# Two attention blocks on one core: warm-ups, one wait and one bank changed in the opening

## The chip, the core and the metric

The kernel runs on one core of a Trainium2 chip. The core has a matrix engine (TensorE, "PE" in the profile; "PEld" is its load of the stationary operand), VectorE ("DVE"), ScalarE ("ACT"), GpSimd ("POOL") and SyncE ("SP", which here only issues DMAs). Each engine works through its own list in order; between engines there are only semaphores. The metric is the time of one execution on the device in microseconds (us); less is better.

## What is computed

Two layers run one after the other on two images of 256 channels and 32 x 32 = 1024 positions, everything in float32. Both layers have the same form:

```
x = x + attention_layer(group_norm(x))       # layer 0, then layer 1
group_norm: 32 groups of 8 channels, eps 1e-5, no scale and no shift
attention_layer(y):                          # l = 1024 positions, 8 heads of 32 channels
    q, k, v = 1x1 convolutions of y, with bias
    attn    = softmax(q^T k / sqrt(32))      # 1024 x 1024 for each head and image
    out     = attn v
    return 1x1 convolution of out, with bias
```

## The kernel before

The work is four iterations `i` (layer 0 image 0, layer 0 image 1, layer 1 image 0, layer 1 image 1) of eight heads `h`, so 32 heads, and each head has 8 chunks `c` of 128 keys in two halves `u` of 512 queries: 16 steps. In each step PE computes a transposed score block (`score`, L934, into the bank `score_t`), ACT takes its exponential into `probs` (L622), PE multiplies chunks by the values (`times_values`, L977, into the bank `acc[h % 2]`), and POOL adds chunks up for the softmax denominator (`psums`, L518), which PE sums over partitions (`denominators`, L994).

The exponential needs the maximum of each query first. So ahead of its use each head has a second set of 16 score blocks, "pieces": `score_for_max` (PE, L951) writes one of three banks `score_q`, and DVE reduces it (`reduce_piece`, L679). After 16 pieces `finish_max` (L687) folds them, PE transposes the result (`transpose_max`, L961) into a bank named by `max_bank`, ACT copies it out (`evac_max`, L565), and SP sends it as a row into the stack of queries (`shift`, L388), where the score matmul subtracts it. In the first head the pieces of the next head run faster than one per step (`FIRST_PACE`), to get ahead.

Matmuls are made of float32r parts: a value is split into a high part and a remainder, and the products hi*hi, hi*lo and lo*hi are added. For the scores the parts are stacked on the partition axis: `load` (SP, L381) copies, for one head, three 128 KB parts into a slot of `q_stack` and three into a slot of `k_stack`; `slot_in[slot]` counts them. For head 0 two of the six are sent by ACT (`first_keys`, L592). For the projections ACT writes the high part (`evac`, L554) and DVE the remainder (`split`, L798).

All lists are written out by hand; tables such as `EARLY_AT` say at which (head, chunk, half) a step stands. The opening, ahead of `body(0)`, is in each engine's list:

- SP: loads of x, of two constant tables and of the weights; then `load` for heads 0, 1 and 2; then `shift` for head 0; then the loop, with `load` of head 3 first.
- DVE: memset of `ones`, statistics (`bn`), the norm's small steps, the normed input and its remainder (`v_next` L780, `xn_lo` L789, in four pairs, with two remainders of weights, L878, behind the first `v_next`), four `split`s, then the reductions of head 0 and five pieces of head 1, with the splits of tiles 8 and 9 behind the second and the fourth of these.
- ACT: high parts of the weights (`high_weights`, L603, behind a wait for the weights), the normed high part (`xn_hi`, L576), the evacuations of the projection.
- PE: the two averages of the norm (`norm_mean` L1074, `norm_variance` L1081), nine warm-up matmuls on `gavg` whose result is not used (L1059; each is two matmul instructions of 128 columns), 10 projection tiles (L1005; a query or key tile is 6 matmuls of 512 columns), and between them the pieces of head 0 and the bias products (L1065). Behind its 16th piece stands the transpose of its maxima, then five pieces of head 1, then `body(0)`.

In `body(0)`, projection tiles 10 and 11 of the same image are computed in the bank `misc` during head 0 (`LATE_AT`). `misc` is one bank, so each user waits for the one before: the variable `prev` holds the semaphore and count of the last reader. The transpose of the maxima of head 1 goes into `misc` too (`i == 0 and h <= 1` in `max_bank`); it stands at chunk 5 of head 0 (`FIRST_TRANSPOSE_AT`), behind tile 11, and waits for tile 11's split.

Of the kernel before, what the change touches and what calls it, by code (L numbers as in the profile page):

```python
# [31 lines left out]
P = 128  # L32
LAYERS, IMAGES, C, T = 2, 2, 256, 1024
HEADS, D = 8, 32
# [18 lines left out]
LOADS = 6  # L53
# [54 lines left out]
FIRST_TRANSPOSE_AT = 5  # L108
DEN_AT, TRANSPOSE_AT, EVAC_MAX_AT, INVERT_AT, NORMALIZE_AT = 3, 2, (2, 1), [(4, 0), (5, 0)], (5, 1)
HIGH_OUT_AT, LOW_OUT_AT = (6, 0), (6, 1)  # L110
WARM_UP = 9
LAST_ORDER = [0, 2, 1, 3]
EARLY_PIECE, EARLY_PIECE_AT = 0, (HEADS - 1, 2)
EVAC_PIECE = 2
# [29 lines left out]
def attention_blocks(nc, x, w, bias, group_avg, ident, out):  # L144
# [3 lines left out]
    with ExitStack() as ctx:  # L148
        def sb(name, shape, dt=F32):
            return ctx.enter_context(nc.sbuf_tensor(name, shape, dt))  # L150
# [4 lines left out]
        def sem(name):  # L155
            return ctx.enter_context(nc.semaphore(name))
# [9 lines left out]
        gavg = sb("gavg", [P, P])  # L166
        idn = sb("idn", [P, P])
        ones = sb("ones", [P, D])
        qk = sb("qk", [P, 4, T])
        qk_hi = sb("qk_hi", [P, 4, T], F32R)  # L170
        q_stack = sb("q_stack", [P, SLOTS, T], F32R)
# [29 lines left out]
        score_t = [bank(f"score_t{u}") for u in range(HALVES)]  # L201
        score_q = [bank(f"score_q{r}") for r in range(MAXBANKS)]
        acc = [bank(f"acc{p}") for p in range(2)]
# [5 lines left out]
        const_in = sem("const_in")  # L209
        ident_in = sem("ident_in")  # L210
        const_set = sem("const_set")
        power_set = sem("power_set")
        gn_step = sem("gn_step")
        gn_root = sem("gn_root")
# [6 lines left out]
        v_evac = sem("v_evac")  # L221
        split_done = sem("split_done")
# [10 lines left out]
        slot_in = [sem(f"slot_in{s}") for s in range(SLOTS)]  # L233
# [5 lines left out]
        max_evac = sem("max_evac")  # L239
# [38 lines left out]
        def max_bank(i, h):  # L278


            if i == 0 and h <= 1:
                return misc[0:CHUNKS, 0:P]
            return acc[h % 2][0:CHUNKS, TQ:TQ + P]

# [60 lines left out]
        def _(sp):  # L345
# [17 lines left out]
            def load(i, h):  # L363

                slot = h % SLOTS
                g, rows = head_rows(h)

                halves = [splits_until(2 * g + part) for part in range(2)]
                counts = [(score_mm, UNITS * (HEADS * i + h - SLOTS + 1)),
                          *((qk_evac, 8 * i + half) for half in halves), *((split_done, 8 * i + half) for half in halves)]  # L370
                wait(sp, *counts[0])
                for stack, tile, rows_of in ((q_stack, 2 * g, {0: qk_hi, 1: qk_hi, 2: qk}),
                                             (k_stack, 2 * g + 1, {0: qk_hi, 2: qk_hi, 1: qk})):
                    wait(sp, *counts[1 + tile % 2])
                    for j, part in rows_of.items():
                        if part is qk:
                            wait(sp, *counts[3 + tile % 2])
                        elif i == 0 and h == 0 and stack is k_stack:

                            continue  # L380
                        sp.dma_start(stack[D * j:D * j + D, slot, :].bitcast(F32),  # L381
                                     part[rows, tile, :].bitcast(F32)).then_inc(slot_in[slot], 16)

            def shift(i, h):


                sp.wait_ge(max_evac, HEADS * i + h + 1)
                sp.dma_start(q_stack[SHIFT:SHIFT + 1, h % SLOTS, :].bitcast(F32).rearrange("o (c p) -> o c p", p=P),  # L388
                             neg_max_t[:, h % 2, :]).then_inc(shift_in[h % 2], 16)
# [51 lines left out]

            for h in range(3):
                load(0, h)
            shift(0, 0)

            sp.wait_ge(w_split, len(COLUMN_GROUPS))
# [94 lines left out]
        def _(act):  # L541
# [64 lines left out]
            def body(i):  # L606
                first, last = i == 0, i == ITERS - 1
                for h in range(HEADS):
                    n = HEADS * i + h
                    for c in range(CHUNKS):  # L610
                        for u in range(HALVES):
# [23 lines left out]
                            if (c, u) == ((FIRST_TRANSPOSE_AT, 1) if first and h == 0 else EVAC_MAX_AT):  # L635
                                if h + 1 < HEADS:
                                    evac_max(i, h + 1)
                                elif not last:
                                    evac_max(i + 1, 0)

            act.wait_ge(const_in, 16 * 2)
            high_weights(0, 0)
            for layer, group in COLUMN_GROUPS[:-1]:
# [27 lines left out]
        def _(dve):  # L671
# [129 lines left out]
            def body(i):  # L801
                first, last, img = i == 0, i == ITERS - 1, (i + 1) % IMAGES
                for h in range(HEADS):
                    for c in range(CHUNKS):
                        for u in range(HALVES):
# [50 lines left out]
                            if no_maxima(i, h) and u == 1:  # L856
                                if 1 <= c <= sums_of(h, last):
                                    add_probs(h, c)

            nc.vector.memset(ones[:, :], 1.0).then_inc(const_set, 1)  # L860


# [54 lines left out]
        def _(pe):  # L917
# [37 lines left out]
            def transpose_max(i, h, prev):  # L955
                m = HEADS * i + h

                pe.wait_ge(max_done, m + 1)
                if prev:
                    pe.wait_ge(*prev)  # L960
                nc.tensor.transpose(max_bank(i, h), neg_max[:, h % 2, :], idn[:, :]).then_inc(max_tr, 1)  # L961
# [91 lines left out]
                if part == 1:  # L1053
                    mm.then_inc(out_mm, 1)

            def warm_up():

                for n in range(WARM_UP):
                    nc.tensor.matmul(acc[0][:, 0:P], gavg[:, :], gavg[:, :], start=True, stop=True)  # L1059

            def bias_through(layer, k):

# [6 lines left out]
            def norm_mean(i, prev):  # L1069

                pe.wait_ge(gn_step, GN_STEPS * i + 6)
                if prev:
                    pe.wait_ge(*prev)
                nc.tensor.matmul(misc[:, HALF // 2:HALF // 2 + CT], gavg[:, :], mv[:, :, 0], start=True, stop=True).then_inc(gn_mean_mm, 1)  # L1074

            def norm_variance(i, prev):

                pe.wait_ge(gn_step, GN_STEPS * i + 10)
                if prev:
                    pe.wait_ge(*prev)  # L1080
                nc.tensor.matmul(misc[:, HALF // 2 + CT:HALF // 2 + 2 * CT], gavg[:, :], g_second[:, :], start=True,  # L1081
                                 stop=True).then_inc(gn_var_mm, 1)
# [8 lines left out]
            def body(i):  # L1091
# [3 lines left out]
                prev = (max_evac, 1) if first else (split_done, 8 * i + 6)  # L1095
                for h in range(HEADS):
                    for c in range(CHUNKS):
# [14 lines left out]
                                    score(i, h + 1, 0, u)  # L1112
                        if c == (FIRST_TRANSPOSE_AT if first and h == 0 else TRANSPOSE_AT):
                            if first and h == 0:
                                transpose_max(i, 1, prev)
                                prev = (max_evac, 2)
                            elif h + 1 < HEADS:
                                transpose_max(i, h + 1, None)
                            elif not last:
                                transpose_max(i + 1, 0, None)  # L1120
# [45 lines left out]
                                        prev = proj_read(i + 1, k)  # L1166


            pe.wait_ge(const_in, 16 * 2)
            norm_mean(0, None)  # L1170
            norm_variance(0, None)
            warm_up()
            for k in range(EARLY - len(FIRST_PROJECT_AT) // 2):
                for part in range(2):
                    project(0, k, part, 0, proj_read(0, bank_before(k)) if k >= 4 else None, prologue=True)
            for n in range(UNITS + AHEAD):
                if n == UNITS:

                    pe.wait_ge(ident_in, 16)
                    transpose_max(0, 0, (bias_done, 1))  # L1180
                score_for_max(0, n // UNITS, n % UNITS)
                for k in [k for k, at in enumerate(FIRST_BIAS_AT) if at == n]:
                    if k == 0:

                        pe.wait_ge(w_in[1], 16 * CT)
                        pe.wait_ge(gn_step, GN_STEPS)
                    bias_through(k // CT, k % CT)
                for j in [j for j, at in enumerate(FIRST_PROJECT_AT) if at == n]:
                    k = EARLY - len(FIRST_PROJECT_AT) // 2 + j // 2
                    project(0, k, j % 2, 0, proj_read(0, bank_before(k)), prologue=True)  # L1190
# [59 lines left out]
```

## Time and profile before

| | before |
|---|---|
| time, median of 3 runs | 590.22 us (589.75 to 590.71) |
| the profiled execution's own time | 587.47 us |
| its span in the trace | 585.7 us |
| busy: PE, DVE, POOL, ACT | 94%, 79%, 81%, 59% of the span |
| mean granted clock of PE | 0.99 of full speed |

The time counts the whole execution; the span is the stretch from the first to the last record, 1.8 us less. The rows further down come from this one execution. "PEclk" there is the clock granted to PE as a share of 2.4 GHz, so that 0.50 is 1.2 GHz; an idle time has behind it, after an arrow, what ended it. A row of the chain of waits says what held the end of the kernel at that point.

### The profile page before, as it was taken

The numbers are of one execution on the slowest core, as the hardware profiler recorded it, in microseconds if no ns is written. First come the engines' busy times: TensorE is split into PE (matmuls) and PEld (weight loads), VectorE is DVE, ScalarE is ACT, GpSimd is POOL, SyncE is SP. The second block draws the span as 40 slices with busy tenths as digits, with TensorE's granted clock in tenths as the row PEclk, the third lists the DMA queues.
The fourth block names the chain that finished last, engine by engine and source line by source line (L and its number), as shares of the span: only waits on it lengthen the run. The fifth ranks groups of instructions, "written<-read, shape, count | busy, mean of one in ns | idle before, by whom it ended". The sixth has DMA issues, their size and how long they took to land.

```text
span 585.7 us, 11188 instructions
## 1 busy us (share of the span) xinstructions
PE 551.1 (94%) x4130; PEld 338.9 (58%) x4130; DVE 461.1 (79%) x796; ACT 345.5 (59%) x667; POOL 473.0 (81%) x231
## 2 busy tenths in 40 slices
PE   3988999999999999999999999899999999999996
PEld 3755544566766565466666566456665556555454
DVE  4497797678788898769778888788777788887786
ACT  4415465756666555766666645775666555665772
POOL 3505788979999998989999999889899999989700
PEclk9998998999999999999999999999999999999999
DMA  7440222223332332333313333331223432333002
GB/s 296 99 97 21 56 55 53 47 67 72 73 73 81 84 74 55 72 74 73 70 42 86 95 73 73 73 73 33 56 60 99 120 72 55 78 92 85 19 20 91
DMA packets 23302, 43.74 MB, mean 75 GB/s; under 512 B 5840, under 2 KB 14288, under 8 KB 23248
## 3 DMA queue, kind: packets, MB, share of 16 engines
q1 hardware_dynamic: 23152, 42.76, 29.5%
q8 instruction: 33, 0.54, 0.4%
q10 hardware_dynamic: 96, 0.26, 0.2%
q14 instruction: 21, 0.17, 0.1%
HBM read 4.33 MB, written 2.10 MB: 11 GB/s over the span
## 4 chain that ended last, share of the span: by engine, by line
PE 75%; DVE 15%; ACT 4%; issue 3%; DMA 2%; POOL 0%; SPq 0%; DVEq 0%; ACTq 0%
PE score_q L951 20%; PE acc L977 19%; PE score_t L934 16%; PE misc L1005 11%; DVE max_part L679 7%; DVE rden L699 5%; PE acc L994 4%; ACT probs L622 2%; DVE qk L798 1%; PE acc L1005 1%; DMA probs<-in_w 1%; ACT xn_hi L576 1%; DVE acc L707 1%; PE score_t L1005 1%; PE score_q L934 1%
## 5 line engine op out<-in xcount | busy, mean ns | idle before, releaser
L679 DVE TENSOR_REDUCE max_part<-score_q 128x1 f32<-128x512 f32 x512 | 329.1, 677 | 101.0 <-PE score_q L951 100.3
L622 ACT ACTIVATE probs<-score_t 128x512 f32<-128x512 f32 x496 | 280.1, 598 | 195.8 <-PE score_t L934 190.7
L518 POOL TENSOR_TENSOR psums<-psums,probs 128x1024 f32<-128x1024 f32 x154 | 367.2, 2385 | 20.8 <-ACT probs L622 0.7
L951 PE MATMUL score_q<-k_stack,q_stack 96*128 96x512 f32 x512 | 219.7, 434 | 11.6 <-DVE max_part L679 9.4
L934 PE MATMUL score_t<-q_stack,k_stack 97*128 97x512 f32 x496 | 202.6, 410 | 5.3 <-ACT probs L622 5.2
L951 PEld LDWEIGHTS score_q<-k_stack,q_stack 96*128 96x128 f32 x512 | 96.8, 190 | 88.8 <-issue 36.2
L977 PE MATMUL acc<-probs,v_now 128*32 128x256 f32 x2048 | 138.1, 387 | 0.0
L934 PEld LDWEIGHTS score_t<-q_stack,k_stack 97*128 97x128 f32 x496 | 94.5, 191 | 38.9 <-ACT probs L622 25.6
L518 POOL TENSOR_TENSOR psums<-probs 128x1024 f32<-128x1024 f32 x30 | 71.6, 2386 | 38.7 <-ACT probs L622 36.1
L977 PEld LDWEIGHTS acc<-probs,v_now 128*32 128x32 f32 x2048 | 53.7, 109 | 64.1 <-issue 37.6
L699 DVE RECIPROCAL rden<-acc 128x128 f32<-128x128 f32 x62 | 58.5, 946 | 1.8 <-PE acc L994 1.8
L537 POOL TENSOR_TENSOR xs<-probs,xs 128x512 f32<-128x512 f32 x1 | 1.3, 1277 | 28.1 <-ACT probs L666 28.1
L1005 PE MATMUL misc<-xn_hi,ws_hi 128*128 128x512 f32 x52 | 21.9, 421 | 0.1
L798 DVE SCALAR_TENSOR_TENSOR qk<-misc,bs,qk_hi 128x512 f32<-128x512 f32 x26 | 19.4, 747 | 2.3 <-ACT qk_hi L554 2.1
L1005 PE MATMUL misc<-xn_hi,ws_lo 128*128 128x512 f32 x52 | 21.0, 403 | 0.0
L1005 PE MATMUL misc<-xn_lo,ws_hi 128*128 128x512 f32 x52 | 20.9, 403 | 0.0
L994 PE MATMUL acc<-psums,ones 128*32 128x256 f32 x248 | 19.1, 380 | 0.5 <-POOL psums L518 0.4
L492 POOL TENSOR_TENSOR ws_lo<-probs,ws_hi 128x256 fp32r<-128x256 f32 (+1 forms) x8 | 8.9, 1150 | 11.3 <-DVE xn_lo L789 7.4
L554 ACT ACTIVATE qk_hi<-misc,bs 128x512 fp32r<-128x512 f32 x26 | 17.7, 682 | 0.0
L503 POOL TENSOR_TENSOR xn_lo<-v_next,xn_hi 128x512 fp32r<-128x512 f32 x12 | 15.4, 1282 | 0.0
L1005 PE MATMUL misc<-attn,ws_hi 128*128 128x512 f32 x48 | 15.3, 400 | 0.0
L994 PE MATMUL acc<-probs,ones 128*32 128x256 f32 x216 | 15.1, 379 | 0.0
(134 smaller groups left out, 405.6 us busy)
## 6 DMA issues: line engine op xcount, KB each, us to landing
q_stack<-qk_hi SPq DMA_DIRECT2D x64, 128.0 KB, 2.3
k_stack<-qk_hi SPq DMA_DIRECT2D x62, 128.0 KB, 2.4
attn<-head_out SPq DMA_DIRECT2D x124, 64.0 KB, 2.0
q_stack<-qk SPq DMA_DIRECT2D x32, 128.0 KB, 2.4
k_stack<-qk SPq DMA_DIRECT2D x32, 128.0 KB, 2.4
v_now<-v_next SPq DMA_DIRECT2D x6, 512.0 KB, 3.1
xs<-in_x SPq DMA_DIRECT2D x4, 512.0 KB, 6.0
probs<-in_w SPq DMA_DIRECT2D x4, 512.0 KB, 5.9
```

Of the source, the lines that this page charges most:

```text
L503: nc.gpsimd.tensor_tensor(xn_lo[:, t, cols], whole_norm(t, u), xn_hi[:, t, cols].bitcast(F32), ALU.subtract).then_inc(xn_split, 1)
L518: nc.gpsimd.tensor_tensor(total, probs[:, 0, :] if a == 1 else total, probs[:, a, :], ALU.add).then_inc(sum_done, 1)
L554: nc.scalar.activation(qk_hi[:, tile, HALF * u:HALF * u + HALF], proj_bank(k, prologue)[:, :], ACT.Identity, bias=proj_bias(tile, layer)). ...
L622: nc.scalar.activation(probs[:, c, HALF * u:HALF * u + HALF], score_bank(i, h, c, u)[:, :], ACT.Exp, scale=SCALE).then_inc(exp_done, 1)
L679: nc.vector.tensor_reduce(max_part[:, h % 2, k:k + 1], score_q[(UNITS * h + k) % MAXBANKS][:, :], AX_X, ALU.max, negate=True).then_inc(max ...
L699: nc.vector.reciprocal(rden[:, cols], where[:, TQ:2 * TQ][:, cols]).then_inc(rden_done, 1)
L798: nc.vector.scalar_tensor_tensor(qk[:, tile, cols], proj_bank(k, prologue)[:, :], proj_bias(tile, layer), qk_hi[:, tile, cols].bitcast(F32 ...
L934: nc.tensor.matmul(score_bank(i, h, c, u)[:, :], k_stack[0:SHIFT + 1, slot, P * c:P * c + P], q_stack[0:SHIFT + 1, slot, HALF * u:HALF * u ...
L951: nc.tensor.matmul(score_q[g % MAXBANKS][:, :], q_stack[0:PARTS, slot, P * c:P * c + P], k_stack[0:PARTS, slot, HALF * u:HALF * u + HALF], ...
L977: mm = nc.tensor.matmul(acc[h % 2][D * j:D * j + D, 0:TQ], v_now[:, c, D * h:D * h + D], probs[:, c, TQ * j:TQ * j + TQ], start=(c == 0), ...
L994: mm = nc.tensor.matmul(where[D * j:D * j + D, TQ:2 * TQ], ones[:, :], part[:, TQ * j:TQ * j + TQ], start=(c == order[0]), stop=(c == orde ...
L1005: mm = nc.tensor.matmul(where, still, moving, start=start and n == 0, stop=stop and n == len(pairs) - 1)
```

## The change

1. DVE fills a new tile `warm` with ones as its very first instruction. PE waits for that alone and runs 13 warm-up matmuls on it ahead of `norm_mean`, one more ahead of `norm_variance`, and nine, as before, after it; all use `warm` in place of `gavg`.
2. ACT's first instruction is a copy of 128 x 32 elements of `warm`, which is not used; it stands ahead of the wait for the weights.
3. SP waits, after `load` of head 0, until all six parts of it have arrived, and only then goes on to head 1.
4. PE runs further warm-ups, into the bank `score_t[1]`, ahead of three pieces (`FILLS`): 8 ahead of the transpose of head 0's maxima, 2 ahead of head 1's fourth piece and 5 ahead of its fifth.
5. The maxima of head 1 of the first iteration are transposed into `acc[1]`, as those of all later heads are. The transpose waits for the sixth split, not for `prev`, and `prev` is no longer moved by it.

```diff
-WARM_UP = 9
+FIRST_WARM_UP, WARM_UP = 13, 9
+FILLS = {16: 8, 19: 2, 20: 5}
...
-            if i == 0 and h <= 1:
+            if i == 0 and h == 0:
                 return misc[0:CHUNKS, 0:P]
             return acc[h % 2][0:CHUNKS, TQ:TQ + P]
...
             for h in range(3):
                 load(0, h)
+                if h == 0:
+                    sp.wait_ge(slot_in[0], 16 * LOADS)
             shift(0, 0)
...
+            act.wait_ge(warm_set, 1)
+            nc.scalar.copy(first_act[:, :], warm[:, 0:D])
             act.wait_ge(const_in, 16 * 2)
             high_weights(0, 0)
...
+            nc.vector.memset(warm[:, :], 1.0).then_inc(warm_set, 1)
             nc.vector.memset(ones[:, :], 1.0).then_inc(const_set, 1)
...
-            def warm_up():
-                for n in range(WARM_UP):
-                    nc.tensor.matmul(acc[0][:, 0:P], gavg[:, :], gavg[:, :], start=True, stop=True)
+            def warm_up(times, where=acc[0]):
+                for n in range(times):
+                    nc.tensor.matmul(where[:, 0:P], warm[:, :], warm[:, :], start=True, stop=True)
...
                             if first and h == 0:
-                                transpose_max(i, 1, prev)
-                                prev = (max_evac, 2)
+                                transpose_max(i, 1, (split_done, 6))
...
+            pe.wait_ge(warm_set, 1)
+            warm_up(FIRST_WARM_UP)
             pe.wait_ge(const_in, 16 * 2)
             norm_mean(0, None)
+            warm_up(1)
             norm_variance(0, None)
-            warm_up()
+            warm_up(WARM_UP)
...
             for n in range(UNITS + AHEAD):
+                if n in FILLS:
+                    pe.wait_ge(v_evac, 4)
+                    warm_up(FILLS[n], score_t[1])
                 if n == UNITS:
                     pe.wait_ge(ident_in, 16)
                     transpose_max(0, 0, (bias_done, 1))
```

PE around the transpose of head 0's maxima, before (the row of two pieces ends head 0, and the pieces behind the transpose are head 1's):

```order
L951 MATMUL score_q<-k_stack,q_stack 128x512 [waits max_red] x2
L961 MATMUL misc<-idn,neg_max 8x128 [waits bias_done,max_done,ident_in]
L951 MATMUL score_q<-k_stack,q_stack 128x512 [waits max_red,slot_in1]
L951 MATMUL score_q<-k_stack,q_stack 128x512 [waits max_red] x4
L951 MATMUL score_q<-k_stack,q_stack 128x512 [waits const_set,max_red,w_split,v_evac]
L934 MATMUL score_t<-q_stack,k_stack 128x512 [waits shift_in0,slot_in0]
```

The same place on PE in the changed kernel:

```order
L961 MATMUL score_q<-k_stack,q_stack 128x512 [waits max_red] x2
L1069 MATMUL score_t<-warm 128x128 [waits v_evac]
L1069 MATMUL score_t<-warm 128x128 x7
L971 MATMUL misc<-idn,neg_max 8x128 [waits bias_done,max_done,ident_in]
L961 MATMUL score_q<-k_stack,q_stack 128x512 [waits max_red,slot_in1]
L961 MATMUL score_q<-k_stack,q_stack 128x512 [waits max_red] x2
L1069 MATMUL score_t<-warm 128x128 [waits v_evac]
L1069 MATMUL score_t<-warm 128x128
L961 MATMUL score_q<-k_stack,q_stack 128x512 [waits max_red]
L1069 MATMUL score_t<-warm 128x128 [waits v_evac]
L1069 MATMUL score_t<-warm 128x128 x4
L961 MATMUL score_q<-k_stack,q_stack 128x512 [waits max_red]
```

The transpose and the fourth and fifth piece of head 1 now stand behind 8, 2 and 5 warm-ups; nothing else has moved there.

SP's DMAs of heads 0 and 1, before (the first four rows are head 0's, the rest head 1's):

```order
L381 DMA q_stack<-qk_hi 32x1024 [waits qk_evac]
L381 DMA q_stack<-qk_hi 32x1024
L381 DMA q_stack<-qk 32x1024 [waits split_done]
L381 DMA k_stack<-qk 32x1024 [waits split_done,qk_evac]
L381 DMA q_stack<-qk_hi 32x1024 [waits qk_evac]
L381 DMA q_stack<-qk_hi 32x1024
```

The same in the changed kernel:

```order
L385 DMA q_stack<-qk_hi 32x1024 [waits qk_evac]
L385 DMA q_stack<-qk_hi 32x1024
L385 DMA q_stack<-qk 32x1024 [waits split_done]
L385 DMA k_stack<-qk 32x1024 [waits split_done,qk_evac]
L385 DMA q_stack<-qk_hi 32x1024 [waits qk_evac,slot_in0]
L385 DMA q_stack<-qk_hi 32x1024
```

Only the wait is new, on head 1's first DMA; everything behind it on SP stands behind that wait.

## Rows read from the trace of the kernel before

**Rows 1.** The page: shares of the chain that ended last, by engine.

```profile
PE 75%; DVE 15%; ACT 4%; issue 3%; DMA 2%; POOL 0%; SPq 0%; DVEq 0%; ACTq 0%
```

**Rows 2.** The chain of waits in time order: start us, us, what.

```profile
8.64 1.28 ACT L603
...
9.93 2.55 ACT ws_hi L603 x8
12.48 0.73 ACT xn_hi L576
...
13.30 0.70 DVE xn_lo L789
...
14.04 4.66 PE score_t L1005 x12
...
21.48 0.70 ACT qk_hi L554
...
23.04 4.10 DMA k_stack<-qk
...
37.50 1.54 issue
...
45.42 2.56 PE misc L1005 x6
...
55.55 0.70 PE misc L1005 x3
```

**Rows 3.** Timeline, opening: start, us, engine, line, operation, count, idle before and releaser.

```profile
7.17 0.56 PE L1074 MATMUL misc<-mv,gavg 128*128 128x2 f32 x2 [7.17 <-DVE mv L743]
...
8.98 4.19 PE L1059 MATMUL acc<-gavg 128*128 128x128 f32 x18
...
10.95 0.16 DVE L774 TENSOR_TENSOR shift_gn<-g_mean,rstd 128x2 f32<-128x2 f32 x1
...
11.60 0.75 DVE L878 TENSOR_TENSOR ws_lo<-probs,ws_hi 128x256 fp32r<-128x256 f32 x2
...
14.04 0.79 PE L1005 MATMUL score_t<-xn_hi,ws_hi 128*128 128x512 f32 x1 [0.87 <-DVE xn_lo L789]
...
14.48 0.69 DVE L789 TENSOR_TENSOR xn_lo<-v_next,xn_hi 128x512 fp32r<-128x512 f32 x1
```

**Rows 4.** Stretches: busy us of PE, PEld, DVE, ACT, POOL; PEclk, DMA, GB/s.

```profile
22.00:23.00 1.00, 1.00 (x11) 1.00 (x10) 0.75 (x1) 0.17 (x1) 0.00 (x0) 1.00 0.90 201
26.00:27.00 1.00, 0.00 (x0) 0.00 (x0) 0.00 (x0) 1.00 (x3) 1.00 (x1) 1.00 0.96 193
42.00:43.00 1.00, 0.57 (x2) 0.52 (x3) 1.00 (x3) 0.00 (x0) 0.00 (x0) 0.50 0.90 205
95.90:99.30 3.40, 3.40 (x19) 1.56 (x20) 2.19 (x5) 1.34 (x3) 2.87 (x7) 0.53 0.18 42
```

**Rows 5.** Timeline of PE, 27 to 62 us.

```profile
27.18 0.50 PE L951 MATMUL score_q<-k_stack,q_stack 96*128 96x512 f32 x1 [1.43 <-DMA k_stack<-qk]
...
58.87 0.27 PE L961 MATMUL misc<-idn,neg_max 128*8 128x128 f32 x1 [1.67 <-DVE qk L798]
```

**Rows 6.** Timeline of SP's queue of DMAs, 20 to 70 us.

```profile
23.60 1.62 SPq L381 DMA_DIRECT2D q_stack<-qk_hi  x2
...
31.30 1.68 SPq L381 DMA_DIRECT2D k_stack<-qk  x1
39.63 0.74 SPq L388 DMA_DIRECT2D q_stack<-neg_max_t  x1
```

**Rows 7.** Timeline of DVE, 27 to 62 us.

```profile
48.44 1.89 DVE L679 TENSOR_REDUCE max_part<-score_q 128x1 f32<-128x512 f32 x3 [2.51 <-PE score_q L951]
...
60.60 1.89 DVE L679 TENSOR_REDUCE max_part<-score_q 128x1 f32<-128x512 f32 x3 [1.88 <-PE score_q L951]
```

**Rows 8.** Timeline of POOL, 55 to 71 us.

```profile
58.01 7.41 POOL L518 TENSOR_TENSOR psums<-psums,probs 128x1024 f32<-128x1024 f32 x3
68.20 2.39 POOL L518 TENSOR_TENSOR psums<-probs 128x1024 f32<-128x1024 f32 x1 [2.78 <-ACT probs L622]
```

More of the change, by code:

```diff
@@ L168, in attention_blocks @@
         ones = sb("ones", [P, D])
+        warm = sb("warm", [P, P])
+        first_act = sb("first_act", [P, D])
         qk = sb("qk", [P, 4, T])
@@ L211, in attention_blocks @@
         const_set = sem("const_set")
+        warm_set = sem("warm_set")
         power_set = sem("power_set")
```

## The prediction

> **What bounds the kernel now.** I read the chain of waits first. PE holds 75% of it and DVE 15% [rows 1], and no engine is left idle long enough in the 500 us behind the opening to absorb a late or an early start: each head starts from the one before. So what the opening gains, all later heads keep, and the forecast is a sum over the opening, read as the chain has it [rows 2]. The reader sees there: a table load of ACT, the weights and the norm on ACT and DVE up to 14.0 us; 24 projection matmuls on PE up to 21.5; the transfer of head 0's stacks, 4.10 us; the pieces on PE and DVE; 1.54 us of PE in the wait for the transpose; a stretch, at 45 us, in which six projection matmuls take 2.56 us, where three take 0.70 later; and [rows 5] 1.67 us before the second transpose. The change touches each of these.
>
> PE's clock shows in the spacing of equal matmuls: 2.56/6 = 0.427 us for 512 columns at 1.2 GHz, 0.70/3 = 0.233 at 2.4 GHz [rows 2]. The granted clock is 0.50 at 42 us [rows 4]. The first 12 projection matmuls take 4.66 us, 0.39 each, so most of them ran slow [rows 2], though the clock's column shows nothing of it that early.
>
> **Part A: table load and first warm-ups.** ACT loads its table at 8.64, when the weights have arrived, and only then casts them [rows 2]. Behind the new copy the load runs while ACT has nothing to do, so the 2.55 us of casts end at 8.64 + 2.55 = 11.2, the norm's last step at 10.95 + 0.16 = 11.1 [rows 3], and the first normed high part at about 11.2 + 0.73 = 11.9 in place of 13.2. Next late is DVE: its two weight remainders, unmoved, end at 11.60 + 0.75 = 12.35 [rows 3]. The first remainder of x starts then, not at 13.30 [rows 2]: 0.95 gained of the 1.28, and PE may start at 13.1, not 14.04. The second remainder follows 14.48 - 13.30 = 1.18 later [rows 2, 3].
>
> If PE is at 2.4 GHz from there on, three matmuls fit into that 1.18, and the other 21 run from 14.27 for 21 x 0.233 = 4.9 us, to 19.2; before it was 21.46, just ahead of the evacuation at 21.48 [rows 2]. That is 2.3 us. If it is slow until 17.4, as the spacing says of before (8 x 0.427 from 14.04), 10 are done by then and the last 14 take 3.3: 20.7, a gain of 0.8. If all 24 are slow, 13.1 + 24 x 0.427 = 23.3, a loss of 1.9. Which it is, the trace doesn't settle. The nine old warm-ups, 18 instructions in 4.19 us (0.233 each, slow), did not bring the full clock to the projections [rows 3]; 13 more ahead of them make some 6 us of unbroken work. But at the full clock the nine would last half as long, 2.1 us, and leave PE idle for some 2 us before 13.1, and a wait of 1.54 [rows 2] preceded the slow clock at 42 us [rows 4]. I take 1.5, the middle of 0.8 and 2.3, and keep -1.9 to 2.3 in mind.
>
> The 13 warm-ups themselves: 26 x 0.233 = 6.1 us from about 1 us on, so at worst they end at 7.1, where the norm's mean starts anyway (7.17 [rows 3]). One more (0.47) stands in the wait for the variance. Nothing is paid unless DVE's memset comes late. The memset and ACT's copy stand in time in which both engines wait for x and the weights; gone that cover, they would cost some tenths.
>
> The Trainium skill (TensorE: Matmul & The Clock Gate, Part 1) says that the same kernel was measured with 6, 11 or 14 slow matmuls, run by run. By that, A would scatter between its ends; no run here yet shows it.
>
> **Part B: head 1's stacks held back.** Head 0 needs six transfers of 131 kB, 786 kB. From 22 to 27 us the engines ran at 201 to 193 GB/s (the first and last of five stretches of 1 us [rows 4]), 993 kB together, so about 207 kB of head 1, issued from 23.60 on [rows 6], went in between. Without them: 207/199 = 1.05 us. More than PE's wait of 1.43 [rows 5] isn't to be had, as the value projections end there; nothing at all is had if the last bytes of head 0 went ahead anyway. I take 1.05. What the wait delays: the 12 DMAs of heads 1 and 2 and behind them the shift of head 0's maxima. The 12 took from 23.60 to 31.30 + 1.68 = 33.0, 0.78 each [rows 6]. They now begin at 27.14 - 1.5 - 1.05 = 24.6 and end at 34.0; the shift, 39.63 before, is wanted at 39.63 - 2.55 = 37.1. So 3.1 us cover it.
>
> The skill (DMA: Bandwidth & Descriptors, Queues, rings and completion order) says that a ring's descriptors are consumed in order. By that rule the last part of head 0, ahead of head 1 on SP's ring, wouldn't be delayed, and B would be nothing; the 993 kB speak against it. That is a rival below.
>
> **Part C: the fillings.** Eight warm-ups at full clock are 16 x 0.117 = 1.9 us, in a wait of 1.54 [rows 2] plus the drain of the piece before: 0.1 us late or so. Slow, they are 3.7 and the transpose 1.9 late. The 2 and 5 (0.5 and 1.2 us) stand where PE waits for DVE, which reduces pieces and splits two tiles and runs dry only at 48.44 - 2.51 = 45.9 [rows 7]. If they keep the clock up: six projection matmuls save 2.56 - 1.40 = 1.16, and three more score matmuls around them 0.2 each, together 1.75 us. DVE, idle 2.51 us there [rows 7], allows that much and no more than 2.5. If the clock falls all the same, 0. I take 1.75 less 0.1.
>
> **Part D: the transpose of head 1.** The wait of 1.67 [rows 5] was for tile 11's split in `misc`; the sixth split is long done. What the transpose needs besides, head 1's maxima, is there, since DVE was at the split of tile 11 by then. Next late would be DVE, but it was idle for 1.88 behind that split [rows 7]. I take 1.65, ends 0 and 1.88. POOL follows: its sums of head 0 start with the second chunk and those of head 1 waited 2.78 us for ACT [rows 8]; D takes 1.65 of that and leaves 1.1.
>
> **Sum:** 1.5 + 1.05 + 1.65 + 1.65 = 5.85 us. The profiled execution took 587.47 (span 585.7): it would take 581.6 (span 579.9). The median, 2.75 above it, goes from 590.22 to **584.4**. One uncertainty is left over: the clock also fell for the 3.4 us from 95.9 to 99.3 (0.53 [rows 4]), worth about 1.5; such a fall may go, stay, or come elsewhere once all work stands 6 us earlier.
>
> **Rivals.** (1) The clock is held from the first warm-ups through all projections: A is 2.3, 583.6. (2) The last part of head 0, queued ahead of head 1's parts, isn't delayed by them, and its 4.10 us have another cause: B is nothing, 585.4. (3) The clock is lost in PE's gaps: A 0.8, C nothing, the eight fillings slow and 1.9 late; 0.8 + 1.05 + 1.65 - 1.9 = 1.6, 588.6. For it speaks that the slow clock at 42 us came behind gaps no longer than those which A leaves; against it that the fillings themselves are work in just those gaps. (4) The change doesn't do what it says: the pieces, not the waits, set the pace and DVE takes everything back; 590. DVE's idle times in the same places [rows 7] speak against it. (5) Slower: SP. If its DMAs behind the new wait took as long as the longest one, 1.68 us [rows 6], 12 would end at 24.6 + 20.2 = 44.8, and the shift, for which all exponentials wait, would be 7.7 late: 590.22 - 5.85 + 7.7 = 592.1. The shift is late from a mean of (37.1 - 24.6)/12 = 1.04 us on, and the kernel slower than before from 1.04 + 5.85/12 = 1.53 on. The mean was 0.78 with ring and engines fuller than they will be.
>
> **How the numbers follow.** Chances: the sum 0.50 (its own range 582.8 to 586), (1) 0.16, (2) 0.12, (3) 0.12, (4) 0.06, (5) 0.04. A measurement of this kernel can tell some 0.2%, 1.2 us, from no change, so "same" is 589.0 to 591.4. Faster hold the first three and most of (3): 0.87; same (4) and a part of (3): 0.09; slower 0.04. The range takes A at 2.3, B at 1.4, C and D at their upper ends and a fall of the clock less at the one end (582), and at the other the sum with A at 0.8, B at nothing and one more fall of 1.5 (587.6); beyond it lie (4), (5), the late part of (3).
>
> **What would show it.** In the profile after: ACT's first cast at 8.6; the first projection matmul near 13.1, its spacing 0.233 (A) or 0.427 at first; the k_stack transfer shorter than 4.1 by a microsecond, PE's wait behind it under 0.5; the clock at 1.00 from there to 60 us, the fillings ending with the wait; the transpose of head 1 without a wait, and DVE's idle time behind it near zero; SP's shift issued as soon as ACT's copy is done. The forecast is wrong if the clock is low between 36 and 48 us, if the shift comes late, or if a saving shown up to 60 us is no longer there at 110.

## The result

The changed kernel took 583.20 us (median of 6 runs, 582.22 to 585.81), the kernel before 589.99 (588.48 to 590.71): a ratio of 0.9885, 95% interval 0.9862 to 0.9909, or 6.8 us less (5.4 to 8.1). The forecast was 584.4 and 5.85 us less. A second measurement of the same kernel (e10 below) gave 0.9888 (0.9863 to 0.9914). The profiled execution took 583.54 us, its span 581.7.

The two profiled executions alone differ by only 3.9 us, and the way to the 6.8 leads through what differs from execution to execution. First the profile after: the page's shares of the chain that ended last, by engine (against [rows 1]).

```profile
PE 71%; DVE 13%; POOL 7%; ACT 4%; issue 2%; DMA 2%; SPq 0%; DVEq 0%; ACTq 0%; POOLq 0%
```

POOL has come into it, with its sums of exponentials in three places between 169 and 460 us. That says nothing of the gain: e5 below, no faster than before, shows 8%.

The chain of waits, from the casts on (start us, us, what; against [rows 2]):

```profile
10.18 2.55 ACT ws_hi L610 x8
12.73 0.72 ACT xn_hi L583
...
13.55 0.70 DVE xn_lo L798
...
14.29 4.34 PE score_t L1015 x12
...
23.30 3.80 DMA k_stack<-qk
...
37.42 1.79 PE score_t L1069 x16
...
44.84 1.38 PE misc L1015 x6
...
53.61 0.70 PE misc L1015 x3
...
55.25 0.11 PE acc L971
```

The first projection matmul comes no earlier than before (14.29 for 14.04), and the k_stack transfer, at 3.80 us, ends at 27.10 for 27.14: up to there nothing was gained in this execution. From there on the forecast holds: the fillings (1.79) take the place of the 1.54 us of waiting, six projection matmuls take 1.38 for 2.56 us, and the second transpose has no wait. The timeline of the opening, all engines (start, us, engine, line, operation, count, idle before and releaser, here and in all timelines below; against [rows 3]):

```profile
0.72 1.28 ACT L649 ACT_TABLE_LOAD   x1 [0.72 <-PEq L1261]
...
1.04 5.91 PE L1069 MATMUL acc<-warm 128*128 128x128 f32 x26 [1.04 <-DVE warm L869]
...
8.95 2.25 PE L1069 MATMUL acc<-warm 128*128 128x128 f32 x18
...
14.29 0.79 PE L1015 MATMUL score_t<-xn_hi,ws_hi 128*128 128x512 f32 x1 [3.09 <-DVE xn_lo L798]
```

The table load stands at 0.72. The nine warm-ups take 2.25 us for 4.19, so the clock was up, but they end at 11.2 and PE then has nothing to do for 3.09 us; the first projection matmul is slow again. Then the timeline of SP, its first two DMAs of head 0 and the shift of the maxima (against [rows 6]):

```profile
20.75 1.80 SPq L385 DMA_DIRECT2D q_stack<-qk_hi  x2
...
39.63 0.74 SPq L392 DMA_DIRECT2D q_stack<-neg_max_t  x1
```

The two take 1.80 us to issue (1.25 before). The timeline of PE at the first piece (against [rows 5]):

```profile
27.15 0.50 PE L961 MATMUL score_q<-k_stack,q_stack 96*128 96x512 f32 x1 [1.48 <-DMA k_stack<-qk]
```

PE still waits 1.48 us for the stacks. The timeline of DVE (against [rows 7]):

```profile
46.50 1.89 DVE L688 TENSOR_REDUCE max_part<-score_q 128x1 f32<-128x512 f32 x3 [0.65 <-PE score_q L961]
...
56.83 3.68 DVE L688 TENSOR_REDUCE max_part<-score_q 128x1 f32<-128x512 f32 x6
```

Its idle times of 2.51 and 1.88 us have shrunk to 0.65 and nothing. The timeline of POOL (against [rows 8]):

```profile
64.41 2.39 POOL L525 TENSOR_TENSOR psums<-probs 128x1024 f32<-128x1024 f32 x1 [0.93 <-ACT probs L629]
```

Its wait of 2.78 is 0.93, as forecast (1.1). The stretches (columns as in [rows 4]):

```profile
13.00:14.00 1.00, 0.00 (x0) 0.00 (x0) 0.45 (x1) 1.00 (x2) 0.00 (x0) 0.87 0.33 131
14.00:15.00 1.00, 0.71 (x2) 0.61 (x3) 0.96 (x3) 1.00 (x3) 0.00 (x0) 0.50 0.12 49
22.00:23.00 1.00, 1.00 (x11) 1.00 (x10) 0.75 (x1) 0.08 (x1) 0.11 (x1) 1.00 0.63 131
26.00:27.00 1.00, 0.00 (x0) 0.00 (x0) 0.00 (x0) 0.97 (x2) 1.00 (x1) 1.00 0.35 70
42.00:43.00 1.00, 0.91 (x5) 0.47 (x3) 1.00 (x3) 0.00 (x0) 0.00 (x0) 1.00 0.94 205
```

The clock falls at 13.7, in that gap, and is whole at 42 us. In the last stretch ahead of the landing, 26 to 27 us, only 70 GB/s move: nothing of head 1 is in the way any more, and head 0 lands no sooner.

### The profile page after: what moved, and what is told of

The parts are those of the page before. It is cut to its first block, busy times and chain, and to the rows that moved or that the text cites. A ratio compares the mean times of both kernels' runs of the same rounds, so it can differ in the third digit from the quotient of the medians.

```text
span 581.7 us, 11307 instructions
## 1 busy us (share of the span) xinstructions
PE 554.3 (95%) x4188; PEld 343.8 (59%) x4188; DVE 461.2 (79%) x797; ACT 345.6 (59%) x668; POOL 472.8 (81%) x231
## 4 chain that ended last, share of the span: by engine, by line
PE 71%; DVE 13%; POOL 7%; ACT 4%; issue 2%; DMA 2%; SPq 0%; DVEq 0%; ACTq 0%; POOLq 0%
PE score_q L961 19%; PE acc L987 18%; PE score_t L944 15%; PE misc L1015 10%; DVE max_part L688 7%; POOL psums L525 7%; PE acc L1004 4%; DVE rden L708 4%; ACT probs L629 2%; PE acc L1015 1%; DMA probs<-in_w 1%; ACT xn_hi L583 1%; DVE qk L807 1%; PE score_q L944 1%; DVE acc L716 1%
```

## The experiments

Each kernel was measured beside the kernel before on one chip, e12 with a single run. The first five each make one part of the change alone; "..." marks lines of an edit that are left out.

**e1, only the transpose of head 1's maxima.**

```diff
-            if i == 0 and h <= 1:
+            if i == 0 and h == 0:
...
-                                transpose_max(i, 1, prev)
-                                prev = (max_evac, 2)
+                                transpose_max(i, 1, (split_done, 6))
```

> The kernel before with only the transpose of head 1's maxima moved to the other bank (part D). The prediction's theory: 1.65 us less (ratio 0.9972), the 1.67 us of PE ahead of that transpose gone, DVE's idle time behind it near zero, and the saving still there at the end of the span. Rival: POOL or DVE takes it back within the first heads, and the ratio is 1.000, with the wait found again ahead of a later denominator or piece.

586.91 us, ratio 0.9951 (0.9931 to 0.9971). The transpose follows without a wait (timeline of PE):

```profile
59.68 0.27 PE L961 MATMUL acc<-idn,neg_max 128*8 128x128 f32 x1
```

From the third exponential to it are 8.40 us, before 10.18: 1.78 saved, and PE's 10.6 us to the next transpose are unchanged. The rival falls. The time fell by 2.9 us, more than this place shows; so it did in e2 and e4, and the section on where the time went comes back to it.

**e2, only the fillings.**

```diff
...
+                if n in FILLS:
+                    pe.wait_ge(v_evac, 4)
+                    warm_up(FILLS[n], score_t[1])
```

> The kernel before with only the fillings (8, 2 and 5 warm-ups ahead of the three pieces; on the old constant tile). The prediction's theory: the clock stays at 1.00 between 36 and 50 us, the six projection matmuls of tile 10 take 1.4 us in place of 2.56, and the time falls by 1.65 us (0.9972); in the trace of the changed kernel DVE's idle time there fell by 1.86, so up to 1.9. Rival: without the earlier warm-ups the clock falls in this place or another, the fillings run slow and the transpose is up to 1.9 us late: ratio 1.000 to 1.003.

587.10 us, 0.9948 (0.9928 to 0.9969). The clock stays up over the whole place (one stretch, columns as above):

```profile
40.00:50.00 10.00, 9.04 (x43) 6.27 (x41) 8.58 (x14) 3.60 (x7) 0.42 (x1) 1.00 0.35 80
```

From the first transpose to the third exponential it takes 7.71 us for 9.65: 1.94 saved. In this trace the clock fell later instead, at 59.3 us for 6.8 us, and PE's 10.6 us from the second transpose to the next became 13.1. The median of the nine runs is 3.1 us below the kernel before all the same.

**e3, only SP's wait.**

```diff
             for h in range(3):
                 load(0, h)
+                if h == 0:
+                    sp.wait_ge(slot_in[0], 16 * LOADS)
```

> The kernel before with only SP's wait between the loads of head 0 and head 1. The prediction's theory: the last part of head 0 lands 1.05 us sooner after its issue, about 3.0 in place of 4.1 us, ratio 0.9982. Rival (the last part is ahead of head 1 in the ring anyway; in the trace of the changed kernel it landed 3.8 us after its issue, with nothing of head 1 beside it): no gain, ratio 1.000, landing at 3.8 to 4.1 us.

589.49 us, 0.9995 (0.9978 to 1.0012). The last part of head 0 in the chain of waits:

```profile
23.61 3.44 DMA k_stack<-qk
```

It lands 0.66 us sooner than the 4.10 of before. So head 1 was in the way, but by less than the 1.05 of the bytes; the time doesn't tell it from nothing.

**e4, only the table load.**

```diff
+            act.wait_ge(warm_set, 1)
+            nc.scalar.copy(first_act[:, :], warm[:, 0:D])
             act.wait_ge(const_in, 16 * 2)
...
+            nc.vector.memset(warm[:, :], 1.0).then_inc(warm_set, 1)
```

> The kernel before with only the memset of the tile and ACT's early copy, so only the table load is moved; PE's list is as before. The prediction's theory: the first normed remainder starts up to 0.95 us sooner where the weights land at 8.6 us, capped by DVE, ratio 0.9984. Rival theory, from the profiles of both kernels, where the weights landed at 8.6 before and 10.1 us after: executions differ in when the weights land, and where they land late ACT's casts are the last link and the whole 1.28 us is saved; the profile of this run then shows the casts right at the landing, and the ratio is 0.9978. If moving the table load itself delays the loads of x or of the weights, the ratio is 1.000 and the weights land at 10 us here as well.

587.10 us, 0.9952 (0.9931 to 0.9972). The weights landed late, at 9.9 us, without the warm-ups too. The old nine warm-ups and the first projection matmul (timeline of PE):

```profile
9.41 3.61 PE L1065 MATMUL acc<-gavg 128*128 128x128 f32 x18
14.08 0.50 PE L1011 MATMUL score_t<-xn_hi,ws_hi 128*128 128x512 f32 x1 [1.06 <-DVE xn_lo L794]
```

The time fell by 2.8 us, more than either theory had (0.9984 and 0.9978). One gain is plain: the load is off the path, 1.28 us. The trace shows a second one: the nine warm-ups, which start at the slow clock and end at 13.0, are followed by the projections after 1.06 us; the first matmul already runs at full clock, and from it to the fourth tile's evacuation it takes 6.29 us, where it took 7.44 in the trace of before. That this comes of the table load isn't shown: e12, the kernel before itself, takes 6.27 behind a gap of 1.68.

**e5, only the warm-ups of the opening.**

```diff
+            nc.vector.memset(warm[:, :], 1.0).then_inc(warm_set, 1)
...
+            pe.wait_ge(warm_set, 1)
+            warm_up(13)
             norm_mean(0, None)
+            warm_up(1)
             norm_variance(0, None)
-            warm_up()
+            warm_up(9)
```

> The kernel before with only PE's warm-ups of the opening (13, 1 and 9 on the new tile); the table load stays where it was, as do the fillings' places, SP and the transpose. The prediction's theory: the warm-ups carry part of A, 0 to 1.3 us (its term less the table's 0.95), ratio 0.998 to 1.000. Theory from the traces so far: the nine warm-ups run at full clock, end near 11.2 us, and where the weights land at 10 us PE then has no work until 15.3, so the clock falls again before or in the projections and nothing is gained, 0.999 to 1.001; from the start of the first projection matmul to the evacuation of the fourth tile it takes 7.1 to 7.9 us as in the other traces.

589.36 us, 1.0008 (0.9984 to 1.0032): nothing. The theory that the nine run at full clock and end near 11.2 us missed in this trace: the clock, up from 5.1 us on, fell at 8.5, ahead of them, and they took 4.19 us again. The first projection matmul is slow behind a gap (timeline of PE):

```profile
9.31 4.19 PE L1063 MATMUL acc<-warm 128*128 128x128 f32 x18
15.84 0.79 PE L1009 MATMUL score_t<-xn_hi,ws_hi 128*128 128x512 f32 x1 [2.34 <-DVE xn_lo L792]
```

The next three are variants of the changed kernel.

**e6, the changed kernel without SP's wait.**

```diff
-                if h == 0:
-                    sp.wait_ge(slot_in[0], 16 * LOADS)
```

> The changed kernel without SP's wait between the loads of heads 0 and 1. If holding back is worth the 1.05 us of the prediction, this is 1.05 us slower than the changed kernel (ratio to before 0.9903 for 0.9885); if 0.3 to 0.65, as from the issue of head 0's last part to the first piece in the traces so far (4.14 before, 3.49 and 3.85 with the wait), 0.989 to 0.9896; if nothing, 0.9885.

582.17 us, 0.9884 (0.9854 to 0.9914): as with the wait. In the whole change, holding head 1 back is worth nothing that can be measured. SP's first two DMAs are slow here as well (timeline of SP):

```profile
19.96 1.78 SPq L385 DMA_DIRECT2D q_stack<-qk_hi  x2
```

**e7, 17 warm-ups for the nine.**

```diff
-FIRST_WARM_UP, WARM_UP = 13, 9
+FIRST_WARM_UP, WARM_UP = 13, 17
```

> The changed kernel with 17 warm-ups in place of 9 behind the norm's variance. In its trace PE had no work from 11.2 to 14.3 us and the clock fell at 13.6. If that gap is what lets the clock fall, the 17 (about 4.0 us at full clock) leave a gap near 1.3 us, the clock stays at 1.00 from 7 us on, the 24 projection matmuls and the evacuation take about 6 us in place of 7.1, and the time is 1.1 us under the changed kernel's (ratio to before about 0.9866). Rival: the clock isn't up when they start in some executions, they take 7.9 us and delay the first projection by 2.5 us; or the clock falls all the same: 0.9885 or above.

581.33 us, 0.9866 (0.9835 to 0.9898), but not for the reason given (timeline of PE):

```profile
9.60 6.43 PE L1069 MATMUL acc<-warm 128*128 128x128 f32 x34
15.79 0.48 PE L1015 MATMUL score_t<-xn_hi,ws_hi 128*128 128x512 f32 x1
```

In this execution the clock had already fallen in the wait for the norm's averages, the 17 took 6.43 us and held the first projection matmul up by some 1.2 us, as the rival has it. Yet the projections behind them ran at full clock throughout (5.77 us), and the sum is no worse. That fits a clock that is held by unbroken work up to the projections, but one trace doesn't show it: the kernel before ran its first projections slow behind a gap of 0.87 us, and all of them at full clock, in e12, behind one of 1.68. And SP's first two DMAs take the old time (timeline of SP):

```profile
20.92 1.25 SPq L385 DMA_DIRECT2D q_stack<-qk_hi  x2
```

**e8, later loads held back until the first weights are in.**

```diff
+            sp.wait_ge(w_in[0], 16 * CT)
             sp.dma_start(idn[:, :], ident).then_inc(ident_in, 16)
```

> The changed kernel with one more wait on SP: the identity, the second layer's weights and the second image are loaded only when the first layer's weights have landed. Theory: the weights land between 8.6 and 10.6 us, execution by execution, since 2.1 MB queued behind them share the engines; alone they land near 7.5, ACT's casts start then, the norm and DVE become the last link (first projection matmul near 13.0 in place of 14.3), and the time falls by 1.0 to 1.3 us below the changed kernel's, ratio to before 0.986 to 0.987. Rival: the ring is served in order, so loads queued behind don't delay the weights; landing and time are as in the changed kernel, 0.9885.

581.85 us, 0.9876 (0.9844 to 0.9909), no clear difference from 0.9885. The weights landed 6.02 us after their issue, inside the range of the others (5.50 to 7.50):

```profile
3.06 6.02 DMA probs<-in_w
```

So what is queued behind them isn't shown to delay them; why their landing varies stays open.

**e9, the changed kernel without the 13 + 1 early warm-ups.**

```diff
-FIRST_WARM_UP, WARM_UP = 13, 9
+FIRST_WARM_UP, WARM_UP = 0, 9
...
             norm_mean(0, None)
-            warm_up(1)
```

> The changed kernel without the 13 warm-ups ahead of the norm's mean and the one ahead of its variance; the nine behind it stay. Theory from the traces: with the early ones the nine run at full clock, end at 11.2 us and leave a gap in which the clock falls (7.1 to 7.8 us from the first projection matmul to the fourth tile's evacuation); without them the nine take some 4 us, the work is unbroken from 9 to 13 us, and with the table load gone the first projection follows by 14.1 (6.3 us in the run with only the table moved). So the early warm-ups are worth nothing or cost up to 1.2 us: ratio to before 0.9865 to 0.9885, and below the changed kernel's. The prediction's theory (they raise A from 0.8 towards 2.3): 0.7 us or more slower than the changed kernel, 0.9897.

581.77 us, 0.9872 (0.9844 to 0.9900), beside 582.40 for the changed kernel on the same chip. The timeline of PE:

```profile
9.21 3.88 PE L1069 MATMUL acc<-warm 128*128 128x128 f32 x18
13.71 0.51 PE L1015 MATMUL score_t<-xn_hi,ws_hi 128*128 128x512 f32 x1 [0.62 <-DVE xn_lo L798]
```

The nine take 3.88 us again, the gap is 0.62, and the projections and the evacuation take 6.28 us. This execution, like that of e11's trace, was the fastest of its six, so the traces flatter these two kernels. The timeline of SP shows the first two DMAs at their old 1.25:

```profile
19.34 1.25 SPq L385 DMA_DIRECT2D q_stack<-qk_hi  x2
```

**e10, the changed kernel once more.** No edit.

> The changed kernel itself once more, beside the others on one chip. It should repeat 0.9885 within 0.002; a second trace shows whether the clock falls in the gap between the nine warm-ups and the projections again, and when the weights land (8.6 to 10.7 us so far).

582.40 us, 0.9888. The second trace repeats the first: a gap of 2.78 us (timeline of PE),

```profile
8.92 2.25 PE L1069 MATMUL acc<-warm 128*128 128x128 f32 x18
13.95 0.50 PE L1015 MATMUL score_t<-xn_hi,ws_hi 128*128 128x512 f32 x1 [2.78 <-DVE xn_lo L798]
```

a clock of 0.72 in the projections (one stretch),

```profile
14.00:20.00 6.00, 5.78 (x18) 4.35 (x19) 4.41 (x8) 2.60 (x4) 2.47 (x4) 0.72 0.02 6
```

and two slow DMAs on SP (its timeline).

```profile
21.07 1.98 SPq L385 DMA_DIRECT2D q_stack<-qk_hi  x2
```

**e11, without the early warm-ups, 11 for the nine.**

```diff
-FIRST_WARM_UP, WARM_UP = 13, 9
+FIRST_WARM_UP, WARM_UP = 0, 11
...
-            warm_up(1)
```

> As the kernel without the early warm-ups, with 11 in place of nine behind the variance: at the slow clock 5.1 us, to 14.1 us, so that the gap ahead of the projections closes. If that gap matters the projections start at full clock in more executions: up to 0.4 us under the kernel with nine. If the weights land early they delay the first projection by up to 1 us: 0.1% above it. No difference within 0.1% is the likeliest.

581.62 us, 0.9883 (0.9854 to 0.9912): as e9, also in the projections (6.28 us), and as expected within 0.1%.

**e12, the kernel before once more.** No edit.

> The kernel before itself, a second trace. The first one, from which the prediction was made, took 587.47 us against a median of 590.2. Theory: it was a lucky one in that the weights landed at 8.57 us; a second should show them near 10 us, the casts at 11.3, the first projection matmul at 15.4 and the 24 projection matmuls with the evacuation at 7.1 to 7.9 us, and a time of 588 to 591. If the weights land at 8.6 again, the landing doesn't differ by execution but by kernel.

588.15 us, the single run. The weights landed at 9.6, the casts came at 10.9 (timeline of ACT),

```profile
9.64 1.28 ACT L603 ACT_TABLE_LOAD   x1 [9.64 <-DMA probs<-in_w]
10.93 2.55 ACT L603 CAST ws_hi<-probs 128x256 fp32r<-128x256 f32 x8
```

and the first projection matmul at 15.05 (timeline of PE).

```profile
15.05 0.50 PE L1005 MATMUL score_t<-xn_hi,ws_hi 128*128 128x512 f32 x1 [1.68 <-DVE xn_lo L789]
```

But the projections took 6.27 us with the evacuation, where I had expected 7.1 to 7.9.

## Where the time went

Start times (us) from the timelines of all 14 profiled executions, and the differences that the parts act on. "table" is where the weights wait for ACT's table load, "early" where the 13 + 1 warm-ups are in:

| | first cast | first projection | 4th evacuation | first piece | 1st transpose | 3rd exponential | 2nd transpose | span |
|---|---|---|---|---|---|---|---|---|
| before (table) | 9.93 | 14.04 | 21.48 | 27.18 | 39.04 | 48.69 | 58.87 | 585.7 |
| e12, before again (table) | 10.93 | 15.05 | 21.32 | 27.01 | 38.84 | 48.44 | 58.62 | 586.4 |
| e1, transpose (table) | 11.93 | 16.04 | 23.93 | 29.62 | 41.45 | 51.28 | 59.68 | 585.1 |
| e2, fillings (table) | 11.33 | 15.45 | 22.56 | 28.24 | 40.13 | 47.84 | 58.02 | 587.3 |
| e3, wait (table) | 10.45 | 14.57 | 22.05 | 27.10 | 38.92 | 48.75 | 58.97 | 587.1 |
| e4, table moved | 9.97 | 14.08 | 20.37 | 26.09 | 37.92 | 47.21 | 57.40 | 584.0 |
| e5, warm-ups (table, early) | 11.73 | 15.84 | 23.02 | 28.83 | 40.65 | 50.09 | 60.24 | 587.0 |
| after (early) | 10.18 | 14.29 | 21.39 | 27.15 | 39.05 | 46.73 | 55.09 | 581.7 |
| e10, after again (early) | 9.84 | 13.95 | 21.71 | 27.47 | 39.37 | 47.10 | 55.44 | 580.6 |
| e6, no wait (early) | 8.68 | 12.80 | 20.62 | 26.41 | 38.31 | 46.00 | 54.35 | 579.5 |
| e7, 17 (early) | 10.50 | 15.79 | 21.56 | 26.64 | 38.53 | 46.24 | 54.58 | 579.7 |
| e8, late loads (early) | 9.17 | 13.28 | 20.66 | 26.44 | 38.33 | 46.06 | 54.40 | 581.1 |
| e9, no early ones | 9.60 | 13.71 | 19.99 | 25.07 | 36.98 | 44.68 | 53.02 | 578.1 |
| e11, no early ones, 11 | 9.90 | 14.02 | 20.30 | 25.38 | 37.28 | 45.00 | 53.34 | 578.5 |

That 584.4 came so near is in part luck. Of the 5.85 us, the warm-ups of part A and all of part B, 1.6 us, brought nothing that shows; the table load, C and D brought somewhat more than forecast, and some 2.5 us came from a place that no term of the sum held.

- **Part A, the table load: too small in the forecast (0.95).** From the first cast to the first projection matmul it is 4.11 or 4.12 us in every row but e7: ACT's casts are the last link, and the whole 1.28 us comes back. The forecast capped it by DVE, from a trace whose weights had landed at 8.6 us; in one other, e6, they landed as early, in the other twelve at 9.1 to 10.6, so that the casts, not the norm, came last for DVE. In e6 the cap didn't bind either: the averages of the norm had run at full clock and DVE was ready sooner.
- **Part A, the warm-ups: nothing, where the forecast had about 0.5 and up to 1.3.** From the first projection to the fourth evacuation: 6.27 to 7.89 us with the old nine behind the table load, 7.10 to 7.82 with the early ones and nine (7.18 alone), 6.28 in e9 and e11, 6.29 in e4. The Trainium skill (TensorE: Matmul & The Clock Gate, Part 1) says that the slow matmuls of one kernel vary by the run; the traces agree, 7.44 and 6.27 us for the kernel before alone. The step that failed is "13 more ahead of them make some 6 us of unbroken work" as a reason to go up from 0.8. In four of the six traces with early warm-ups (after, e6, e8, e10) the clock did come up, and that made the nine too short to reach the projections: they ended 2.0 to 3.1 us ahead of them, and the clock fell between 13.3 and 14.9 us. In the other two, e5 and e7, it had fallen by 8.5 and 7.8 us, in the waits of the norm. The gap behind the nine had been named, and weighed too lightly; the one ahead of them had not. That the gap makes the clock fall is argued from these traces: no run closes it behind warm-ups at full clock. And e5's interval, from 0.9 us less to 1.9 more, shuts out the 1.3, but not the 0.5.
- **Part B: missed.** 1.05 forecast; 0.64 alone (from the evacuation to the first piece 5.05 us in e3, 5.68 to 5.72 in before, e12, e1, e2 and e4), and nothing inside the change (5.76 in both its traces, 5.79 without the wait). The failed step is that the bytes of head 1 alone set the landing; inside the change the issue of head 0's own DMAs did, 1.80 and 1.98 us for the first two in place of 1.25. Where the wait stays and the first two take 1.25 (e7, e9, e11), it is 5.08 again. Rival (2), in which head 0's last part isn't delayed by what stands behind it, had the size of B inside the change right, at nothing, but not the reason: with the wait alone that part landed 0.66 us sooner (e3). The Trainium skill (DMA: Bandwidth & Descriptors, Queues, rings and completion order) says that descriptors are consumed in ring order; by e3 that doesn't keep a transfer free of what is queued behind it. Rival (5) is out: the shift was issued at 39.63, at once.
- **Part C: right,** 1.94 to 1.97 for 1.65 against the trace of before, 1.6 to 2.1 against all traces without the fillings; the transpose came on time (from the first piece to it 11.8 to 11.9 us in every row).
- **Part D: right,** 1.8 for 1.65.

The low end of the forecast's range doesn't follow from its own terms: 2.3, 1.4, 1.75, 1.88 and 1.5 for a fall of the clock are 8.8 us, which is 581.4, not 582.

Up to the second transpose, and counted from the landing of the weights (the first cast, or 1.28 before it where the table stands in between), the kernel before took 50.2 and 49.0 us, the changed one 44.9 and 45.6: some 4.3 us less. That is the table (1.28), the fillings (1.95) and the transpose (1.8), less some 0.7 by which the changed kernel's two traces took longer, mostly in the projections. With 6.3 to 7.9 us there in kernels that are alike, that 0.7 isn't shown to be due to the early warm-ups: on average 7.45 us in the five traces with them and nine, 7.24 in the five with the old nine behind the table load.

The rest comes later, as the forecast had left open. Behind the second transpose all kernels take the same, 525.1 to 525.4 us in the six traces whose clock stays up from 50 to 570 us (e1, e6, e7, e9, e10, e11): what the opening gains is kept. Each slow stretch of 3.4 us or more in between adds 1.2 to 2.5 us. The seven traces that have all of parts C and D show two of them (after, at 225 to 235 us; e8, at 90 to 95), the other seven show eight (one each in before, e12, e4 and e5, two each in e2 and e3, none in e1). The mean granted clock of all runs says the same beyond the traces: 0.986 in the 56 runs of the kernel before that stand beside e1 to e12, 0.993 in the 12 of the changed kernel. Of the difference, 0.0075, the opening explains 0.003 (6.8 us of slow clock at 42 us gone, 3.4 us in the projections come); the other 0.0046 is 1.6 slow stretches of 3.4 us less in a run. An estimate makes that some 2 us: a stretch costs 1.7 us on average in the traces, and 1.0 us by the way the span of those 56 runs falls with their clock. So most of the last 2.5 us are slow stretches that became rarer; why they did was not tried.

The parts show it too. e1, e2 and e4 fell by 2.9, 3.1 and 2.8 us, 1.1 to 1.5 more than the places that they change (1.78, 1.94, 1.28), and their runs have a mean clock of 0.987, 0.994 and 0.988, beside 0.985 for the kernel before on their chip (in e2, 0.006 of that is the place itself). All five parts alone add up to 8.6 us, each known to 1.0 to 1.4 us only, so they don't contradict the 6.8.

A version without the 13 + 1 early warm-ups is as fast at least: e9 and e11 lie 0.6 and 0.8 us below the changed kernel on the same chip, with intervals that overlap. Its traces have the two shortest spans, 578.1 and 578.5 us.

## What to carry to other kernels

A forecast of 1% from one trace rests on how typical that trace is: where a load from memory is the last link, ask for a second profile before a term is capped by its landing. Warm-ups help only if the clock is still up when the work comes; more of them, earlier, made the later ones run faster in four traces of six and opened the very gap they were to close. To size them at full clock, from the last wait to the first real matmul, is a proposal: in e7's trace, which was to test it, the clock wasn't up. Waits in the middle, with a known length and known neighbours, could be priced to 0.3 us from the rows.

## What was not expected

Adding 28 matmul instructions ahead of the projections moved a fetch of instructions, PE's to judge by e9, where PE's list alone differs from the changed kernel's. It is one packet of the instruction queue, here in the second trace of the changed kernel, from 21.5 to 22.0 us (the DMA queues; queue, kind: packets, MB, share of the engines):

```profile
q8 instruction: 1, 0.02, 13.8%
```

In e9 it comes from 28.5 to 29.0 (the same view):

```profile
q8 instruction: 1, 0.02, 16.5%
```

In all kernels without the early warm-ups it comes between 27.7 and 33.6 us, in those with them between 20.1 and 22.8. There it falls together with SP's first DMAs of head 0 in after, e5, e6, e8 and e10, and in all five the first two take 1.78 to 2.21 us to issue; in e7 it is all but past when they start (20.1 to 21.0, they start at 20.92), and they take 1.25 as everywhere else. That is how part B was lost, as far as coincidence in 14 traces shows it; a kernel that moves the fetch alone was not run. And the clock's column reads 1.00 up to its first change, slow or not: in the kernel before the nine warm-ups ran at 0.233 us each under a 1.00 [rows 3], so in an opening the spacing of equal matmuls tells the clock, not the column.
